# Cross-attention and a ternary feed-forward on one core: the scores of four groups in one set of four PSUM banks, with a rebuilt opening

## What was changed

The plain scores of all four groups now go into one set of four banks; after both maxima of tile t+1 are taken, the turned scores of tile t go into the same four banks, and the next plain scores wait for the exponentials of tile t. Queries and keys have three places instead of two, keys are turned through the bank of the projection (Y), and the low parts of the maxima are computed on GpSimd instead of VectorE. VectorE takes both maxima at the start of its step and the layernorm statistics after the scaling of the outputs. The probabilities have one place, and the upper half of a bias is loaded together with the lower. In the opening the first loads are issued in another order and on another queue, the low parts of the projection's weights move to GpSimd, two of their four blocks move into the first step, and TensorE runs filler matmuls on a constant (`keep_awake`).

```diff
-        S = ctx.enter_context(nc.psum_tensor("S", [P, 2, 512], fp32))
-        ST = ctx.enter_context(nc.psum_tensor("ST", [P, 2, 512], fp32))
+        SS = ctx.enter_context(nc.psum_tensor("SS", [P, GROUPS, 512], fp32))
+        S, ST = SS[:, 0:2, :], SS[:, 2:4, :]
...
+        q_places = (qT[:, 0, :], qT[:, 1, :], xqT[:, :, :].rearrange("p a n -> p (a n)").bitcast(fp32))
+        k_places = (kT[:, 0, :], kT[:, 1, :], k_side[:, 2, :])
...
-            def scores(t, pair, nth):
+            def scores(t):
                 if t.there():
-                    if nth == 0:
-                        pe.wait_ge(k_placed, t.n + 1)
-                        pe.wait_ge(q_placed, t.n + 1)
-                    wait(pe, maxed, t.n * 2 + nth)
+                    pe.wait_ge(k_placed, t.n + 1)
+                    pe.wait_ge(q_placed, t.n + 1)
+                    wait(pe, exp_done, (t.n - 1) * 2)
                     for hd in range(PER_GROUP):
-                        for j in range(2):
-                            r = rows(2 * pair + j)
-                            last = pe.matmul(S[:, j, hd * P:(hd + 1) * P], qT[r, t.half, hd * P:(hd + 1) * P], kT[r, t.half, :],
+                        for g in range(GROUPS):
+                            last = pe.matmul(SS[:, g, hd * P:(hd + 1) * P], q_places[t.n % 3][rows(g), hd * P:(hd + 1) * P], k_places[t.n % 3][rows(g), :],
                                              start=True, stop=True)
                     last.then_inc(scored, 1)
-            def turned_scores(t, pair):
+            def turned_scores(t):
                 if t.there():
-                    wait(pe, exp_done, t.n * 2 + pair)
-                    for j in range(2):
-                        r = rows(2 * pair + j)
-                        pe.matmul(ST[:, j, :], kT[r, t.half, :], qT[r, t.half, :], start=True, stop=False)
+                    pe.wait_ge(maxed, min(t.n + 2, TILES) * 2)
+                    for g in range(GROUPS):
+                        pe.matmul(SS[:, g, :], k_places[t.n % 3][rows(g), :], q_places[t.n % 3][rows(g), :], start=True, stop=False)
...
             def project(t):
                 if t.there():
                     pe.wait_ge(ol_ready, t.n + 1)
                     wait(pe, x_done, t.n)
+                    pe.wait_ge(k_placed, min(t.n + 5, TILES))
...
-            def step(t, weights=nothing, placed=nothing):
-                turned_scores(t, 0)
-                scores(t.ahead(1), 1, 0)
-                less_maxima(t, 0)
+            def step(t, turning=nothing, later=nothing):        # TensorE
+                scores(t.ahead(1))
                 values(t.ahead(-1))
-                weights(t)
-                turned_scores(t, 1)
-                scores(t.ahead(1), 0, 1)
-                less_maxima(t, 1)
-                placed(t)
+                turning(t)
                 turn_k(t.ahead(2))
                 turn_q(t.ahead(2))
+                turned_scores(t)
+                less_maxima(t)
                 project(t.ahead(-2))
+                later(t)
                 turn_m(t.ahead(1))
...
+            def keep_awake(bank, n):
+                for _ in range(n):
+                    pe.matmul(bank[:, P:2 * P], ones[:], ones[:], start=True, stop=True)
+            pe.wait_ge(consts, 1)
+            keep_awake(O, 5)
             straight(0, 1, turn_k)
+            keep_awake(O, 7)
             straight(0, 1, turn_q)
-            straight(0, 1, lambda t: scores(t, 1, 0))
-            straight(0, 1, lambda t: scores(t, 0, 1))
             pe.wait_ge(k_placed, 1)
             straight(1, 2, turn_k)
+            keep_awake(O, 2)
+            straight(0, 1, scores)
             straight(1, 2, turn_q)
+            turn_wc(0)
+            turn_wc(1)
+            pe.wait_ge(k_placed, 2)
+            keep_awake(Y, 4)
             straight(0, 1, turn_m)
-            for hd in range(PER_GROUP):
-                turn_wc(hd)
-            straight(0, 16, step)
+            def awake(t):
+                pe.wait_ge(k_placed, t.n + 3)
+                keep_awake(Y, 16)
+            straight(0, 1, lambda t: step(t, last_wc, awake))
+            pe.wait_ge(wct_ready, PER_GROUP)
+            straight(1, 2, lambda t: step(t, nothing, awake))
+            straight(2, 16, step)
...
             def step(t, totals=nothing, scales=nothing):        # VectorE
                 residual(t.ahead(-3))
-                totals()
-                ln_stats(t.ahead(3))
-                maxima(t.ahead(1), 1, 0)
+                maxima(t.ahead(1), 0)
+                maxima(t.ahead(1), 1)
                 turn_den(t.ahead(-1))
                 invert_den(t.ahead(-1))
                 spread_rden(t.ahead(-1))
+                totals()
+                scale_o(t.ahead(-1))
+                ln_stats(t.ahead(3))
                 scales()
-                maxima(t.ahead(1), 0, 1)
-                low_m(t.ahead(1))
-                scale_o(t.ahead(-1))
                 place_m(t.ahead(1))
...
             def step(t):                                        # GpSimd
+                low_m(t.ahead(1))
                 ln(t.ahead(3))
                 low_o(t.ahead(-1))
...
+            def attend(t):                                      # ScalarE
+                place_k(t.ahead(2))
+                place_q(t.ahead(2))
+                exps(t, 0)
+                exps(t, 1)
+                high_o(t.ahead(-1))
             def first_pass(t):
-                exps(t, 0)
-                sum_abs(t, 0)
-                sum_abs(t, 1)
-                exps(t, 1)
-                place_k(t.ahead(2))
-                place_q(t.ahead(2))
-                sum_abs(t, 2)
-                high_o(t.ahead(-1))
+                attend(t)
+                for part in range(3):
+                    sum_abs(t, part)
```

More of the change, by code:

```diff
@@ L142, in build @@
         pairs = (S, ST, TD)
[L143 to L148, removed]
         Y2 = (Y, O)
@@ L245, in between @@
                 loads(t, t.n + 2 - WCHUNKS, weights_used)
-            for n in range(2):
-                straight(n, n + 1, load_x)
-                straight(n, n + 1, load_k)
+            straight(0, 2, load_x)
+            sp.dma_start(bc[:], b_c.unsqueeze(0).to_broadcast([P, D])).then_inc(b_in, 16)
+            sp.dma_start(wc_in, w_c.rearrange("(r p) c -> p r c", p=P)).then_inc(w_c_in, 16)
             straight(0, 2, load_v)
+            straight(2, 3, load_k)
             straight(2, 3, load_x)
+            straight(3, 4, load_k)
+            straight(3, 4, load_x)
             straight(0, 2, lambda t: load_w(t, t.n))
-            straight(3, 5, load_x)
-            straight(2, 4, load_k)
+            straight(4, 5, load_x)
             straight(0, 2, first_pass)
@@ L328, in ln, with low_m, low_wc @@
                         pool.wait_ge(b_in, 16)
-                    if isinstance(t.n, int) and t.n >= TILES - 2 * KD:
+                    if isinstance(t.n, int) and t.n >= TILES - 3 * KD:
                         pool.wait_ge(wc_placed, PER_GROUP)
                     pool.tensor_tensor(x_tile(t), xs[:, t.half, :], bc[:], ALU.add).then_inc(bc_added, 1)
+            def low_m(t):
+                if t.there():
+                    slots = m.rearrange("p (g s) -> p g s", s=HD)
+                    pool.wait_ge(maxed, t.n * 2 + 2)
+                    pool.tensor_copy(mh[:], slots[:, :, 0:PER_GROUP]).then_inc(mh_ready, 1)
+                    pool.wait_ge(mh_ready, t.n + 1)
+                    pool.tensor_tensor(slots[:, :, PER_GROUP:2 * PER_GROUP], slots[:, :, 0:PER_GROUP], mh[:].bitcast(fp32), ALU.subtract).then_inc(ml_ready, 1)
+            def low_wc(hd):
+                pool.wait_ge(wct_ready, hd + 1)
+                pool.tensor_tensor(wcL[:, hd, :], wc_t[:, hd, :], wcH[:, hd, :].bitcast(fp32), ALU.subtract).then_inc(wc_placed, 1)
             def low_o(t):
@@ L387, in step2 @@
                 add_bo(t.ahead(1))
-            straight(0, 3, ln)
-            straight(0, 30, step)
+            straight(0, 2, ln)
+            straight(0, 1, low_m)
+            low_wc(0)
+            straight(2, 3, ln)
+            low_wc(1)
+            straight(0, 1, step)
+            low_wc(2)
+            low_wc(3)
+            straight(1, 30, step)
             pool.wait_ge(q_turned, TILES)
@@ L404, in _ @@
         def _(act):
-            act.dma_start(wc_in, w_c.rearrange("(r p) c -> p r c", p=P)).then_inc(w_c_in, 16)
-            act.dma_start(bc[:], b_c.unsqueeze(0).to_broadcast([P, D])).then_inc(b_in, 16)
+            for n in range(2):
+                act.dma_start(k_in[:, n:n + 1, :], ctx_in[n:n + 1].rearrange("t p n -> p t n")).then_inc(k_got[n], 16)
             def place_k(t):
@@ L415, in place_q @@
                     act.wait_ge(q_turned, t.n + 1)
-                    act.activation(qT[:, t.half, :], T[:], ACT.Copy).then_inc(q_placed, 1)
+                    act.activation(q_places[t.n % 3], T[:], ACT.Copy).then_inc(q_placed, 1)
             def exps(t, pair):
                 if t.there():
```

(103 more changed lines are left out.)

30 lines of the change are left out of this document (13 added, 17 removed).

## The program it belongs to

```python
def _L0_xattn_ref(q, k, v, Wc, bc):          # q: layernorm(x); k, v: ctx_512
    qh = q.reshape(b, s, N_GROUPS, HEADS_PER_GROUP, HEAD_DIM).transpose(0, 2, 3, 1, 4)
    ...
    scores = jnp.einsum('bghsd,bgtd->bghst', qh, kh) * scale
    probs = jax.nn.softmax(scores, axis=-1)
    out = jnp.einsum('bghst,bgtd->bghsd', probs, vh)
    out = out.transpose(0, 3, 1, 2, 4).reshape(b, s, D_MODEL)
    return out @ Wc.T + bc

def bit_linear(x, w, b):                     # x: rows rounded to 8 bits; w: rounded to -1, 0, 1
    ...
    return jnp.einsum('bsd,hd->bsh', x_ste, w_ste) + b

x = x + _L0_xattn_ref(_layernorm(x, axis=-1), ctx_512, ctx_512, ...)
gate = silu(bit_linear(n, gate_w, gate_b)); val = bit_linear(n, val_w, val_b)   # n: layernorm(x)
x = x + bit_linear(gate * val, out_w, out_b)
```

## Where the time went without the edit

| what | value |
|---|---|
| time, median of 3 runs | 645.5 us (645.5 to 646.63) |
| the profiled execution's own time | 646.57 us |
| its span in the trace | 644.6 us |
| PE busy | 614.1 us (95%) |
| VectorE (DVE) busy | 543.4 us (84%) |
| ScalarE (ACT) busy | 421.6 us (65%) |
| GpSimd (POOL) busy | 394.6 us (61%) |
| chain that ended last | PE 89%, DVE 5% |
| exponentials (L422), mean of one | 1025 ns |
| plain scores (L587), turned scores (L597), records | 1024 and 256 |

### One profiled run, no edit

One profiled execution on the slowest core, in us unless ns is written; L12 is line 12 of the kernel. 1 busy time (PEld: TensorE's weight loads), 2 busy tenths in 40 slices (PEclk: granted clock), 3 DMA queues, 4 the chain that ended last, 5 costly groups with the idle time before them and its releaser, 6 DMA issues.

```text
span 644.6 us, 11765 instructions
## 1 busy us (share of the span) xinstructions
PE 614.1 (95%) x4019; PEld 333.8 (52%) x4050; DVE 543.4 (84%) x1002; ACT 421.6 (65%) x618; POOL 394.6 (61%) x363
## 2 busy tenths in 40 slices
PE   4799999999999999999799999999999999999995
PEld 3556666666666666645344444444444444444441
DVE  2688888888788888867899999999999999999982
ACT  2565566665788777884676766767676766767552
POOL 4354444444444444333878778787878778787771
PEclk9999999999999999999899999999999999999998
DMA  7364445444689897662243534544453434544333
GB/s 223 90 190 142 134 136 134 144 134 142 132 203 240 207 223 180 156 138 56 49 90 82 92 83 97 83 106 82 92 91 82 90 85 96 90 98 84 89 81 82
DMA packets 156442, 77.84 MB, mean 121 GB/s; under 512 B 114272, under 2 KB 138848, under 8 KB 156256
## 3 DMA queue, kind: packets, MB, share of 16 engines
q1 hardware_dynamic: 155712, 75.79, 50.3%
q10 hardware_dynamic: 672, 1.31, 0.6%
HBM read 41.42 MB, written 8.39 MB: 77 GB/s over the span
## 4 chain that ended last, share of the span: by engine, by line
PE 89%; DVE 5%; issue 2%; DMA 1%; ACT 1%; POOL 1%; POOLq 0%; SPq 0%; DVEq 0%; ACTq 0%
PE ST L700 11%; PE S L700 11%; PE TD L700 10%; PE O L710 9%; PE Y L710 8%; PE S L587 6%; PE ST L597 6%; PE O L621 5%; PE Y L635 5%; PE Y L637 4%; PE Y L636 4%; PE TD L626 4%; PE TD L574 2%; PE TD L567 1%; PE ST L604 1%
## 5 line engine op out<-in xcount | busy, mean ns | idle before, releaser
L368 POOL TENSOR_TENSOR h<-PT,w_in 128x1024 f32<-128x1024 f32 x64 | 151.3, 2365 | 52.5 <-ACT PT L520 27.5
L526 ACT ACTIVATE h<-h,quant_h 128x1024 f32<-128x1024 f32 x64 | 70.1, 1142 | 103.2 <-DVE quant_h L911 103.2
L336 POOL TENSOR_TENSOR oL<-h,oH 128x512 fp32r<-128x512 f32 x32 | 40.9, 1279 | 93.7 <-ACT oH L428 93.7
L894 DVE TENSOR_REDUCE peak_c<-h 128x1 f32<-128x1024 f32 x64 | 77.7, 1215 | 15.9 <-POOL h L368 15.6
L700 PE MATMUL ST<-w_up,xqT 128*128 128x512 bf16 x337 | 82.0, 383 | 2.7 <-DVE PT L887 2.3
L753 DVE TENSOR_REDUCE m<-S 128x8 f32<-128x1024 f32 x64 | 77.2, 1207 | 6.7 <-PE S L587 6.3
L700 PE MATMUL TD<-w_up,xqT 128*128 128x512 bf16 x329 | 79.2, 381 | 2.1 <-DVE PT L887 1.8
L700 PE MATMUL S<-w_up,xqT 128*128 128x512 bf16 x336 | 80.4, 379 | 0.4
L587 PE MATMUL S<-kT,qT 32*128 32x128 f32 x1024 | 77.9, 292 | 2.1 <-DVE m L753 1.3
L597 PE MATMUL ST<-qT,kT 32*128 32x512 f32 x256 | 74.0, 655 | 3.1 <-ACT PT L422 2.5
L422 ACT ACTIVATE PT<-ST 128x1024 f32<-128x1024 f32 x43 | 44.1, 1025 | 48.0 <-PE ST L604 48.0
(11 more groups left out here) (101 smaller groups left out, 1284.4 us busy)
## 6 DMA issues: line engine op xcount, KB each, us to landing
h<-in_x SPq DMA_DIRECT2D x32, 256.0 KB, 2.8
w_in<-in_L_ffn_gate_w SPq DMA_DIRECT2D x32, 256.0 KB, 3.0
w_in<-in_L_ffn_val_w SPq DMA_DIRECT2D x32, 256.0 KB, 3.4
w_in<-in_L_ffn_out_w SPq DMA_DIRECT2D x32, 256.0 KB, 4.0
out<-y_out SPq DMA_DIRECT2D x32, 256.0 KB, 2.2
k_side<-in_ctx SPq DMA_DIRECT2D x32, 64.0 KB, 2.6
v_in<-in_ctx SPq DMA_DIRECT2D x32, 64.0 KB, 3.3
X<-in_L_xattn_Wc ACTq DMA_DIRECT2D x1, 1024.0 KB, 6.4
```

Source lines behind the costliest of these rows:

```text
L368: pool.tensor_tensor(h[t.half][:, part, :], gate[:, part, :], val[:, part, :], ALU.mult).then_inc(h_ready, 1)
L526: act.activation(half_h, half_h, ACT.Identity, bias=ROUND, scale=quant_h[:, t.n % 4:t.n % 4 + 1]).then_inc(hr_ready, 1)
L894: dve.tensor_reduce(peak_c[:, t.n % 4, pair:pair + 1], h[t.half][:, 2 * pair:2 * pair + 2, :].rearrange("p c n -> p (c n)"), AX.X, ALU.max ...
```

## Forecast, written ahead of the run

TensorE was taken to set attention's pace; a ring of 8.0 us through it and VectorE, taken as 8.1, saves 9 us over 31 tiles and the opening 4: 645.5 - 9 - 4 = 632.5 us, range 622 to 645.

## Timing with the edit

Run time went down by 1.5%.

The changed kernel takes 637.42 us (median of 4 executions, 636.07 to 640.27) against 646.07 us for the kernel before beside it: a ratio of 0.985 (95% interval 0.9814 to 0.9886), 8.6 us faster. The profiled execution was the fastest of the four (636.07 us, span 634.3 us). The other three had up to 0.6% less mean granted clock on TensorE, in the order of their times.

What follows compares the result with a forecast made beforehand.

Steps and rivals of the forecast that it cites:

- The step, forecast at 8.1 us: Attention, one tile: from 8.38 us to 8.1, about 0.3 us off each of 31 tiles, 9 us.
- the ring through both engines: Attention step, TensorE and VectorE: placing 0.76, residual 0.60, maxima 1.2 each, turned scores 1.1, projection 2.75, hand-overs 0.4: 8.0 us.
- the hand-overs: Attention step: waits passed between engines, put at some 0.4 us of the 8.0 us.
- The open term: Attention, TensorE: 16 plain scores with four row groups in flight, 1.0 to 1.7 us; at 1.7 the step is about 8.4.
- The way to the other side: Attention: scores limited by weight loads, VectorE late, step 8.6 us, adds 7 us, opening's gain lost, 649 us; slower 0.12.
- The opening, forecast at 4 us: Before the steady steps: filler matmuls and earlier loads give back about 4 us; first scores had taken 2.09 us.
- The forecast of 632.5 us: Whole kernel: 645.5 - 9 - 4 = 632.5 us, range 622 to 645, faster 0.82.
- the 13 us forecast: Whole kernel: 9 us from attention's tiles and 4 us from the opening, feed-forward unchanged.

## Afterwards

### Why the prediction was right, and where it was not

The parts of the gain are compared by a fixed event, the moment at which VectorE places the maxima of a tile (tiles are numbered from 0), in the two profiled executions. These took 646.57 us before and 636.07 us after.

**The main cause.** In the steady part of attention a tile takes 8.10 us instead of 8.39, and 27 such steps gave 7.8 us. TensorE works without a gap in the steady step of the changed kernel, and with one of 0.12 us before. The plain scores, turned scores and subtracted maxima of a tile took 2.90 us in two interleaved halves, in one of which the plain scores waited for a maximum; now they take 1.10 + 1.14 + 0.23 = 2.47 us, with the plain scores of four row groups in flight at once. Of these 0.43 us the projection behind them takes back 0.20 (2.95 us instead of 2.75). When only the order of issue was set back to two row groups, the scores took 1.65 us, the step 8.58 us and the kernel 651.2 us, slower than the kernel before (647.2 us beside it). The rebuilt opening gave another 5.0 us, and 4.3 us were lost again in the last step of attention, of which 2.6 came back before the first result.

**The step, forecast at 8.1 us: right, and in part by luck.** The prediction added up the ring through both engines (place the maxima, residual, two maxima, turned scores, projection) to 8.0 us, to be raised if the scores were slow. It came to 8.09, and the trace shows why both views fit: the two maxima end at 108.84 us and TensorE finishes its other work at 108.89. But the terms were off in both directions. Turned scores with subtracted maxima took 1.38 us instead of 1.1 and the projection 2.95 instead of 2.75, while the hand-overs took 0.05 instead of 0.4. The open term, 1.0 to 1.7 us for the plain scores, came out near its lower end, 1.10. For its upper end the prediction had a step of 8.4 us; with two row groups, at 1.65 us, it was 8.58. TensorE: Matmul & The Clock Gate of the Trainium skill, Part 3 on packing small matmuls, says that matmuls in distinct row groups run at the same time and that a weight load overlaps one in another row group; the trace agrees as far as 1.65 us with two groups against 1.10 with four, a factor of 1.5 rather than 2.

**The way to the other side, scores held by their weight loads and a step of 8.6 us: did not occur.** 32 records took 1.10 us, 0.034 us each, below the 0.05 us that the kernel before showed. Whether the weight loads set these 1.10 us is not shown; they were in flight for 0.98 us. The step that this way gave is the one that two row groups would have brought, 8.58 us.

**The opening, forecast at 4 us: size nearly right (5.0), reason wrong.** The prediction gave the gain to filler matmuls and earlier loads. The new order of the loads alone, put into the kernel before, brought the placing for tile 2 only 0.8 us forward, because the queries wait for the layernorm and not for the keys. The fillers do bring the first scores to their full rate (1.17 instead of 2.09 us), yet without them that placing comes 2.9 us earlier, since two blocks of 3.77 us of fillers lie on the chain themselves. So the gain comes from other parts. By the first placing 3.9 of the 5.0 us are there: 0.7 from the loads, 0.5 from the fillers, and 2.6 from the rest. Of this rest 2.2 us are the four banks themselves, as the traces show: with two banks the second half of the first plain scores waits for a maximum, and scores and maxima take 6.75 us; with four, also at half rate, all are issued at once and it is 4.51. The prediction did not count this. From the first placing to the second the step falls from 12.47 to 9.60 us (7.02 without fillers), and the next one grows from 6.97 to 8.83 (7.95 without). In the first of these the kernel before turned all four blocks of the projection's weights ahead of its first step; the new one puts two of them into the step and their low parts on GpSimd. Which of these counts most was not separated. The same page of the Trainium skill, Part 1, says that TensorE starts throttled and that activity releases it; the 2.09 and 1.17 us agree, and the runs add what such activity costs when it stands in the way. In the time of the whole kernel the fillers' cost is not shown: without them it took 635.3 us, 2.1 below the changed kernel by the medians, but the scatter of the two overlaps.

**The end of attention: left out of the sum, and the largest part of the miss.** The forecast of 632.5 us lies 4.9 us below the measured 637.4. The profiled execution, the fastest of the four, gained 10.4 of the 13 us forecast: 7.8 instead of 9 in the steps, 5.0 instead of 4 in the opening, -1.7 between the placing for tile 30 and the first result, and -0.7 in the feed-forward. The other three executions took 0.5 to 4.2 us longer, and what took longer in them is not known. The prediction counted the new order's gain for all tiles and did not look at where VectorE's program leaves its loop. There a variance for the feed-forward waits for ScalarE to round a whole set of weights. In the old order of banks this was hidden (8.25 us for the last step). In the new one the maxima of the next tile stand between it and TensorE, and ScalarE's new order brings it the square later: the last step takes 12.56 us, of which 3.63 are idle time of TensorE, followed by a stretch at a granted clock of 0.66. With that variance moved behind the maxima the last step took 8.16 us and the kernel 633.25 us. That this is close to the forecast is luck in part, as the opening's 5.0 us have other reasons than the forecast's 4. The 2.6 us that came back behind the last step belong to the same place: with the variance moved, the way from the last placing to the first result was 47.96 us, close to the 47.32 before and not the 44.71 of the changed kernel. In that execution, the longest of its four, most of the gain was lost there to a wait of TensorE for VectorE and a lower clock; the other three were 2.3 to 2.7 us faster.

**What the four banks are not: the only way to this step.** The kernel before, with nothing changed but VectorE's statistics put behind the scaling, also ran steps of 8.11 us, because the plain scores then no longer waited for a maximum. Its time stayed the same (ratio 1.0012, 0.9976 to 1.0047): in its profiled execution, the longest of ten, single steps of 9 to 15 us took the gain back. In the longest of them ScalarE waited 5.17 us for the DMA that transposes rounded weights and TensorE waited for ScalarE; another, at tile 3, came without such a wait, at a granted clock of 0.59. With the biases loaded early the ratio was 0.9954 (0.9927 to 0.9981), and ScalarE still waited 8.7 us in all for that DMA between 160 and 290 us. In the changed kernel it waited 1.9 us over the same part. That its new order on ScalarE (both exponentials first, all rounding after) is what makes it robust is a guess and was not tried alone. The three places for queries and keys and the low parts on GpSimd were not tried alone either.

### What to carry to other kernels

When an operation is split over row groups, see how many are in flight by the order of issue: a reordered loop was worth 0.5 us per step here. A step that becomes shorter meets what was hidden, so look at the places where a loop's program is entered and left, and at every engine whose late instruction now stands between two that hurry. Filler matmuls cost their own length where the work behind them is ready: look whether they lie on the chain of waits.

### What the runs showed of the hardware

- An idle stretch of 3.63 us on TensorE was followed by about 4 us at the lower of its two levels (projection matmuls 0.43 us apart instead of 0.23), so the wait cost more than its length.
- In the opening of the kernels without fillers the matmuls ran at half their later rate (2.09 against 1.17 us for the same scores) while the row of that stretch gave a granted clock of 1.00: there the durations tell the level, the row does not.
- At half rate 32 records of plain scores with four row groups in flight took as long (2.09 us) as 16 records with two (2.08 us), a factor of 2; at the full rate 32 records took 1.10 us with four and 1.65 us with two, a factor of 1.5.
- The first projection matmul behind the subtracted maxima, which run on four row groups, showed 0.43 us in the chain instead of 0.23, in every step of the changed kernel that was looked at, where in the kernel before it stood behind the query transposes: 0.2 us of what packing gained.
